# Recurrence's output transposed by DMA from SBUF to SBUF instead of by TensorE

### Which function is being tuned?

```python
def layer(x):                          # one batch element: [2048, 2048]
    xn = layernorm(x)
    q, k, v = split_heads(xn @ Wq), split_heads(xn @ Wk), split_heads(xn @ Wv)   # 16 heads x 128
    q, k = elu(rope(q)) + 1, elu(rope(k)) + 1
    beta = clip(sigmoid(xn @ Wg + bg), 0.8, 0.9995)                              # one per token, head
    for t in range(2048):              # state S [128 x 128] and z [128] per head
        S = S * beta[t] + outer(k[t], v[t])
        z = z * beta[t] + k[t]
        y[t] = (q[t] @ S) / (q[t] @ z + 1e-6)
    s = y @ Wo + bo
    g = silu(qlinear(silu(qlinear(xn, wq_gate)) * qlinear(xn, wq_up), wq_down))  # int weights, 5632 wide
    return x + s * g
```

### Which lines change?

The four TensorE transposes of a unit's y and ScalarE's copy from PSUM are gone. ScalarE issues, at the place in its list where the copy was, four DMA transposes of 128x128 bf16 each, one per head, from `yb` into `ys`. Who waited for TensorE's transposes or for the copy (`yT_mm`, `yT_act`) now waits for the transfers (`yT_in`, 64 counts per unit), among them the mask that overwrites the buffer of y. Two waits on TensorE that guarded bank 7 against the copy now ask for y itself, or are gone.

```diff
--- before.py
+++ after.py
@@ -214,7 +214,7 @@
         score_mm, masked = sem("score_mm"), sem("masked")
         numer_mm, state_mm = sem("numer_mm"), sem("state_mm")
         den_ve, y_ve, s_add, s_mul, sb_act = sem("den_ve"), sem("y_ve"), sem("s_add"), sem("s_mul"), sem("sb_act")
-        yT_mm, yT_act = sem("yT_mm"), sem("yT_act")
+        yT_in = sem("yT_in")
         yt_out, yt_in = sems("yt_out", 2), sems("yt_in", 3)
         wo_in, wo_mm, wo_act, s_out = sems("wo_in", 4), sem("wo_mm"), sem("wo_act"), sems("s_out", 2)
         xn_out, xa_in, xb_in, xt_ve = sem("xn_out"), sem("xa_in"), sem("xb_in"), sem("xt_ve")
@@ -498,7 +498,7 @@
                     if u >= 0 and SEQ[u][0] < NG - 1 and SEQ[u][1] % 4 == 3:
                         g, c = SEQ[u]
                         b, _ = block(u)
-                        e.wait_ge(yT_act, u + 1)
+                        e.wait_ge(yT_in, 64 * (u + 1))
                         e.dma_start(yt_sp[g, c // 4, :, :], ys[b][:]).then_inc(yt_out[b], 16)
                     if w == 40:
 
@@ -580,7 +580,7 @@
 
                 def decays(t, w):
                     if w >= 2:
-                        e.wait_ge(yT_act, w - 1)
+                        e.wait_ge(y_ve, w - 1)
                     e.wait_ge(dec_ve, DEC * t + 3)
                     e.transpose(pb[7][0:128, 400:416], bscr[:], ident16[:])
                     e.matmul(pb[7][0:128, 416:432], bscr[:, 127:128].broadcast_to([16, 128]), ident16[:],
@@ -613,12 +613,6 @@
                         mm = e.transpose(pbh[3][:, h * 128:(h + 1) * 128], qb[:, h * 128:(h + 1) * 128], ident[:])
                     mm.then_inc(qkT_mm, 1)
 
-                def transpose_y(u):
-                    e.wait_ge(y_ve, u + 1)
-                    for h in range(HG):
-                        mm = e.transpose(pbh[7][:, h * 128:(h + 1) * 128], yb[:, h * 128:(h + 1) * 128], ident[:])
-                    mm.then_inc(yT_mm, 1)
-
                 def scores(u, gates):
                     if u:
                         e.wait_ge(masked, u)
@@ -636,7 +630,6 @@
                     a0 = c * H + g * HG
                     S = S_b[g % 2]
                     if u:
-                        e.wait_ge(yT_act, u)
                         e.wait_ge(y_ve, u)
                     for t in at_step(w):
                         e.wait_ge(xnT_act, 2 * (t + 1))
@@ -704,8 +697,6 @@
                         logits(t, w)
                     if 0 <= w - 1 < NU:
                         transpose_qk(w - 1)
-                    if 0 <= w - 2:
-                        transpose_y(w - 2)
                     if 0 <= w < NU and w != 1:
                         project(w, "q")
                     if w == NU:
@@ -728,7 +719,7 @@
                     if w == NU:
                         out_proj(0, 3, 0, 12)
 
-                e.wait_ge(yT_act, NU)
+                e.wait_ge(yT_in, 64 * NU)
                 for tb in range(4):
                     out_proj(0, tb, 12, KT)
                 for dt in range(1, DT):
@@ -1007,7 +998,7 @@
                     e.wait_ge(score_mm, u + 1)
                     if u:
                         e.wait_ge(numer_mm, u)
-                        e.wait_ge(yT_mm, u)
+                        e.wait_ge(yT_in, 64 * u)
                     e.tensor_tensor(heads(Am), heads(pb[4]), mask[:, None, :].broadcast_to([128, HG, 128]),
                                     ALU.mult).then_inc(masked, 1)
 
@@ -1365,12 +1356,13 @@
                 def y_out_(u):
                     c = SEQ[u][1]
                     b, stored = block(u)
-                    e.wait_ge(yT_mm, u + 1)
+                    e.wait_ge(y_ve, u + 1)
                     if c % 4 == 0 and b < 2 and stored:
                         e.wait_ge(yt_out[b], 16 * stored)
-                    e.activation(ys[b][:].rearrange("p (h t) -> p h t", h=HG)[:, :, c % 4 * 128:(c % 4 + 1) * 128],
-                                 pbh[7][:, 0:512].rearrange("p (h t) -> p h t", h=HG), AF.Copy
-                                 ).then_inc(yT_act, 1)
+                    for h in range(HG):
+                        a = h * 512 + c % 4 * 128
+                        e.dma_start(ys[b][:, a:a + 128], yb[:, h * 128:(h + 1) * 128], transpose=True
+                                    ).then_inc(yT_in, 16)
 
                 def deviation(t):
                     if t == 0:
```

### Where does the old version spend its time?

One profiled execution on the slowest core, in us unless ns is written; L12 is line 12 of the kernel. 1 busy time (PEld: TensorE's weight loads), 2 busy tenths in 40 slices (PEclk: granted clock), 3 DMA queues, 4 the chain that ended last, 5 costly groups with the idle time before them and its releaser, 6 DMA issues.

```text
span 2738.5 us, 41280 instructions; the slowest of 8 cores (2725.5 to 2738.5 us)
## 1 busy us (share of the span) xinstructions
PE 2659.3 (97%) x14092; PEld 1267.2 (46%) x14092; DVE 1505.0 (55%) x2588; ACT 884.4 (32%) x1191; POOL 332.3 (12%) x398
## 2 busy tenths in 40 slices
PE   5999999999999999999999999998999999999997
PEld 2555555555554444444444444443444444444443
DVE  3767776666665000556555565544665555565554
ACT  3444443333333212222222233332322222233332
POOL 1222223333222000000000000000000000000000
PEclk9999999999999999999999999999999999999999
DMA  9535657756312543455555536777544445435764
GB/s 192 115 65 90 117 100 128 118 79 134 80 61 46 134 114 114 81 88 84 91 88 105 91 79 154 184 200 178 104 82 92 89 82 113 89 80 142 185 187 129
DMA packets 75386, 306.89 MB, mean 112 GB/s; under 512 B 8880, under 2 KB 17200, under 8 KB 55216
## 3 DMA queue, kind: packets, MB, share of 16 engines
q0 software_dynamic: 29072, 195.11, 38.9%
q1 hardware_dynamic: 46112, 109.13, 14.5%
HBM read 409.14 MB, written 67.11 MB: 174 GB/s over the span
## 4 chain that ended last, share of the span: by engine, by line
PE 88%; DMA 4%; DVE 4%; issue 2%; ACT 2%; SPq 0%; DVEq 0%; POOL 0%; ACTq 0%; POOLq 0%
PE pb L740 38%; PE pb L566 19%; PE pb L825 18%; PE pb L687 8%; DMA wsl<-wv 2%; DMA ein_l<-xT 1%; DVE bnst L928 1%; PE pb L629 1%; PE pb L600 1%; PE pb L577 1%; PE pb L609 0%; DVE kb L983 0%; PE pb L619 0%; ACT qkT L1363 0%; PE pb L656 0%
## 5 line engine op out<-in xcount | busy, mean ns | idle before, releaser
L566 PE MATMUL pb<-wsl,xnT 128*128 128x512 bf16 x3072 | 699.8, 381 | 12.8 <-DMA wsl<-wq 5.2
L566 PEld LDWEIGHTS pb<-wsl,xnT 128*128 128x128 f16 x3072 | 292.0, 98 | 336.3 <-issue 20.7
L740 PE MATMUL pb<-xt,raw 128*128 128x512 f16 x1408 | 333.3, 380 | 1.7 <-ACT gset L1446 1.7
L1140 DVE TENSOR_TENSOR glow<-pb,glow 128x512 f32<-128x512 f32 x88 | 60.9, 692 | 369.7 <-PE pb L740 369.7
L1140 DVE TENSOR_TENSOR gset<-pb,gset 128x512 f32<-128x512 f32 x176 | 121.4, 690 | 206.5 <-PE pb L740 148.7
L740 PEld LDWEIGHTS pb<-xt,raw 128*128 128x128 f16 x1408 | 137.6, 98 | 169.6 <-issue 4.6
L825 PE MATMUL pb<-gu,wdr 128*128 128x512 bf16 x968 | 213.2, 379 | 0.0
L740 PE MATMUL pb<-xr,raw 128*128 128x512 f16 x704 | 170.9, 387 | 10.1 <-DVE raw L1101 7.2
L1468 ACT ACTIVATE wdr<-wdr,nzero 128x2816 f16<-128x2816 f16 x64 | 166.2, 2632 | 43.1 <-DMA wdr<-wdc 43.1
L687 PE MATMUL pb<-yto,wob 128*128 128x512 bf16 x768 | 177.5, 381 | 0.0
L426 POOL DMA_DIRECT2D raw<-wgu x86 | 46.3, 538 | 1060.4 <-DVE wsum L1134 518.0
(11 more groups left out here) (138 smaller groups left out, 3422.6 us busy)
## 6 DMA issues: line engine op xcount, KB each, us to landing
raw<-wgu POOLq DMA_DIRECT2D x88, 1024.0 KB, 9.8
wdr<-wdc POOLq DMA_DIRECT2D x64, 704.0 KB, 6.7
wdc<-wd POOLq DMA_DIRECT2D x16, 1408.0 KB, 15.9
xb<-x SPq DMA_DIRECT2D x16, 1024.0 KB, 6.1
s_sp<-sst SPq DMA_DIRECT2D x16, 1024.0 KB, 8.3
yT<-eg SPq DMA_DIRECT2D x64, 256.0 KB, 4.3
ein_s<-s_sp SPq DMA_DIRECT2D x62, 256.0 KB, 6.8
ein_x<-xT SPq DMA_DIRECT2D x62, 256.0 KB, 8.2
```

What stands on the lines that cost most here:

```text
L566: mm = e.matmul(pb[i][:], xcols(k, c), wsl[slot][:, k * 512:(k + 1) * 512], start=(k == 0), stop=(k == KT - 1))
L740: mm = e.matmul(bank[:], wt[:, a + k * 128:a + (k + 1) * 128], x[:, b + k * step:b + k * step + 512], start=(first and k == 0), stop=(k == ...
L1140: e.tensor_tensor(etiles(m)[t][:], bank[:], etiles(m)[t][:], ALU.add).then_inc(signal, 1)
```

### How long did it take before?

| what | us |
|---|---|
| time, median of 3 runs (lowest, highest) | 2741.73 (2740.58, 3087.99) |
| the profiled execution's own time | 2740.35 |
| its span on the slowest core, core 6 | 2738.5 |
| spans of the eight cores | 2725.5 to 2738.5 |
| TensorE matmul busy | 2659.3 (97%) |
| VectorE busy | 1505.0 (55%) |
| ScalarE busy | 884.4 (32%) |
| GpSimd busy | 332.3 (12%) |
| stretch 70 to 500 us: TensorE, VectorE, ScalarE busy | 418.26, 296.77, 192.70 |
| stretch 500 to 785 us: TensorE, VectorE, ScalarE busy | 285.00, 185.59, 101.03 |
| share of TensorE's lines in the chain of waits | 88% |

### Did it help?

The edit cost 10.1% of the run time.

The changed kernel takes 3022.82 us (median of 4 executions, 3007.39 to 3412.14) against 2741.15 us before: ratio 1.101, 95% interval 1.098 to 1.104, slower by some 275 us. The forecast was 2868.

The account below looks back on a forecast made before the run. The prediction took TensorE to bound the kernel where the change acts. From 2742 us, 14 off for TensorE, 136 added for late landings and some 4 for the last y gave about 2868 us, range 2745 to 3060.

Parts of the forecast that it names:

- TensorE's four transposes cost 0.22 us a step: Before the projection at 652.41: removing four transposes from TensorE saves 0.22 us a step, 14 us over 64 steps, all on the path.
- the mask's wait closes a ring through VectorE and ScalarE: Mask overwriting y's buffer waits for four DMA transposes; excess delays mask, y, state, ScalarE's copies and next transposes every step.
- nothing in it can be made up: VectorE and ScalarE work in a fixed order, so delay beyond the slack of 3.8 us cannot be recovered.
- the four take 6 us: The four DMA transposes of a step were taken to land in 6 us, between 3.6 overlapped and 14.4 one by one.
- The free time of 3.8 us in the ring: Slack before the mask's wait costs time: 3.48 us to the mask, 0.50 VectorE wait after, less 0.22 for the shorter step.
- 2.2 us too many, times 62 steps, 136 us: Landing of 6 us exceeds the slack of 3.8 by 2.2 us in each of 62 steps, adding 136 us.
- 9 us in every step: Upper case: the four transposes taking 9 us would give 3055 us; no separate chance given.
- ScalarE gains four issues: ScalarE loses a copy that sets no end and gains four DMA issues; no size given.
- Some 4 us ahead of the output projection: After the last step: the last y's landing ahead of the output projection adds some 4 us.

### Why the kernel got slower, and where the prediction was wrong

The main cause, shown: where a bulk load is in the DMA engines together with them the DMA transposes land late, and the next mask, which overwrites the buffer they read, waits for them. Of the 63 steps from one mask to the next, 18 beside bulk loads added 217.5 of 249.7 us; the mask waited 337.2 us in all. With that wait taken away (the transposes read a constant tile and not y, and the mask waits for none of them) the kernel took about 2838 us (ratio 1.035) and not 3018 (1.101), and the steps beside the projection weights took 12 us and not 39. The transposition itself is not what holds them: y copied plainly in four transfers of 576 packets took up to 29.7 us to land, as transposes do (640 packets, 28.9 us), and in one transfer of 144 packets 16.1 us. Packets and transfers fell together there; that the packets count is seen in the changed kernel's trace, where beside the projection weights 616 packets of y's queue and 619 of the bulk queue were moved in the same 26 us.

That agrees with the Trainium skill, "DMA: Bandwidth & Descriptors", section "Queues, rings and completion order", which says that an engine goes round its queues and changes at whole packets only; the trace agrees with those 616 and 619 packets, and a turn took 0.67 us.

The prediction point by point:

- That TensorE's four transposes cost 0.22 us a step and all of it is on the path, 14 us: right in size, since undisturbed steps, those with no bulk load beside them, took 11.82 us in place of 12.04 in every kernel whose copies landed in time. In the changed kernel none of it was seen; its undisturbed steps take 12.17 us, because the wait sets them.
- That the mask's wait closes a ring through VectorE and ScalarE: right. That nothing in it can be made up: wrong. VectorE's last operation for k took 0.68 us in the undisturbed step and 1.44 before, when an addition of GpSimd ran beside it.
- That the four take 6 us: right for an undisturbed step, 6.19 us from first issue to mask. The free time of 3.8 us in the ring was too small: it was some 5.8. The prediction let the transposes begin where ScalarE's copy of y stood, after the copy of qkT (1.2 us), and had no term for the 0.76 us that VectorE made up. In the trace the first issue comes 0.22 us after the copy of the state begins (1076.29 and 1076.07) and before that of qkT, so the excess is 0.35 us (12.17 less 11.82) and not 2.2.
- The step that failed is the last one, "2.2 us too many, times 62 steps, 136 us": one typical landing for all steps. The bulk loads were named, but only as a reason to lift the typical value. Undisturbed steps gained 0.13 us and not 2.2, and 18 steps beside bulk loads gained 3.5 to 27 us each. The sum was 126 us where some 275 were measured; that the range up to 3060 held it is luck, since its upper end stood for 9 us in every step.
- That ScalarE gains four issues was said and given no price. They take 1.27 us each, over 5 us a step, more where transfers of earlier steps are still out (three in 10.48 us), and hold up its exponentials of k: with the mask's wait gone, VectorE waited 207.7 us for those, 0.6 before, and the kernel was still some 95 us above the one before. How much of these is ScalarE's time alone stays open: with the issues moved to SyncE the last 30 steps gained 7 us in place of 21, but VectorE waited for SyncE's own loads instead (92.7 and 58.3 us), and that kernel took 2875 to 2894 us.
- Some 4 us ahead of the output projection: about right. From the last mask to the first product with the last group's y it was 6.4 us and is 10.0 (874.7 to 881.1, and 1124.2 to 1134.2).

The Trainium skill, "VectorE: DVE Perf Modes", section "The three transpose paths", puts a 128x128 bf16 transpose by DMA at 1309 ns beside 390 ns on TensorE. In the trace the issue alone held ScalarE's list for 1265 ns, near the first, but the data landed 2.4 us after it at the median and 28.9 us at most; the four on TensorE, pipelined, took 0.22 us of its time together.

### What carries over to other kernels?

Price a transfer inside a dependency ring by its worst landing and not by its median: list the bulk loads step by step, count the packets that one engine must serve for the small transfer, and take for each a turn beside the large ones, and some microseconds ahead of the first (4.5 to 4.8 here). Look at when each bulk load is issued: nine loads of the down projection's weights, 1.4 MB each, cost some 11 us each here, and seven of the same size, issued just ahead of a mask and so 6 us ahead of the next transposes, some 3. Where the ring can't be opened with another buffer, keep the work on an engine, or make it one transfer of few packets; here one plain copy of 144 packets in place of four with 576 was worth some 70 us. Moving a bulk load by some microseconds, or the issue to another engine, passes part of the loss on as long as other waiting transfers stand in the way: holding the 1.4 MB loads back until the transposes had landed saved 60 us in the nine steps and cost 40 in others.

### What did the runs show of the hardware that was not expected?

- A transposing DMA of 128x128 bf16 kept ScalarE's list for 1.27 us (median; plain copy of the same tile 0.62, a single copy of four times the size 0.47), and used 160 packets; the plain one used 144. Where transfers of earlier steps had not landed, three such issues took 10.48 us.
- The issues began before ScalarE's earlier copy had ended: the first at 1076.29, while the copy of the state ran from 1076.07 for 0.64 us.
- The four small transfers beside six 1 MB loads landed after up to 29 us, alone after 1.9 to 2.4 us (median). Their first packet moved 4.5 us after the issue, and from there the packets of the two queues alternated, 616 and 619 in 26 us.
- VectorE's operation of 128x512 elements for k took 1.35 us beside an operation of GpSimd and 0.67 us without one.
- After a stall of TensorE the granted clock was 0.70 to 0.73 in the next 6 to 7 us (a mean of the two levels, 1.2 and 2.4 GHz), after it had been 0.50 in the stall itself beside the projection weights.
